# A three-layer image kernel: 5x5 taps in two column phases, another owner for the low part and for the turned lines

## The chip, the cores and the metric

The kernel runs on one core of one Trainium2 chip. Its time is the device time in microseconds (us) of one execution. A core has five engines that run side by side, each with its own queue of instructions: TensorE (PE, matmuls), VectorE (DVE), ScalarE (ACT), GpSimd (POOL) and SyncE (SP), which here issues every DMA. They wait for each other through semaphores. On chip, data lies in SBUF (128 partitions) and in PSUM (eight banks that matmuls write).

## The reference

Input x is (4, 64, 256, 256) in float32. Layer 0 is an attention block and a feed-forward block with depthwise convolutions; layer 1 is a linear attention along rows, one along columns, and a feed-forward block. The parts that matter here:

```python
def _mffn(x, in_w, dw3, dw5, out_w, fW):            # layer 0; x is already normalised
    t = _conv1x1(x, in_w)                            # 64 -> 256 channels
    x1, x2 = (t[:, :192], t[:, 192:])
    d1 = _dwconv(x1, dw3)                            # 3x3 on 192 channels
    x_gate, x1_2 = (d1[:, :128], d1[:, 128:])
    x2 = _dwconv(x2, dw5)                            # 5x5 on 64 channels
    y = gelu(x_gate) * concatenate([x1_2, x2], axis=1)
    y = _conv1x1(y, out_w)                           # 128 -> 64, then an 8x8 patch FFT filter

h = xe + _lin_attn(_ln(xe), row weights)             # layer 1
h = h + _lin_attn(_ln(h.swapaxes(1, 2)), col weights).swapaxes(1, 2)
f = gelu(_ln(h) @ w1.T + b1) @ w2.T + b2
out = moveaxis(h + f, -1, 1)
```

## The kernel before, in words

The kernel is a row of phases with a barrier behind each. Three are touched: `conv_ffn` (layer 0's feed-forward), `line_attention` when it is called for columns, and `ffn` (layer 1's feed-forward). Within a phase each engine has its own written-out loop; nothing is planned at run time, so the order on each queue is the order in the code.

`conv_ffn` works on strips of 8 image rows, 128 strips in all, one per round. A round has ten slots `m`; SP, PE and ACT walk the same slots. One round does this: 1x1 convolutions into the 128 gated channels ("narrow", slots 1, 3, 5) and into the 128 others ("wide", slots 6 and 8, nine strips ahead, `AHEAD`); one "band" per slot; the gate's 3x3 taps as 16 DVE instructions (L1597); GELU on ACT (L1557); the product on DVE (`hidden`, L1607); and for the strip before, `project` (PE slots 3, 4), `copy_y` (ACT), `frequencies` (PE 5, 6), `weigh` (DVE, L1615), `back` (PE 8, 9) and `out` (DVE, L1624). DVE runs the 16 taps with `hidden` behind taps 2 and 4, `weigh` behind 9 and 11, `out` behind 13 and 15.

The 3x3 taps of 64 more channels and the 5x5 taps of the last 64 are the bands. ACT copies the wide result to `wide`, SP stores it to DRAM (`t23`), loads it back as windows (`load_window`, L1362): 6 channels x 20 rows for a 5x5 group, 7 x 18 for a 3x3 group, one padded image row per partition. PE multiplies a window by banded matrices that hold the vertical taps, one matmul of 256 columns for each horizontal tap: five or three (L1461). Each float32 matmul of the code shows as two in the trace. Twenty groups cover 16 rows of output, so a round does ten of them, 82 matmuls in the trace. Two groups share a PSUM bank; ACT copies the pair (`copy_made`, L1546, L1550), SP stores each group to `d23` (L1371), and `load_other` (L1382, slot 4) brings a strip of all 128 channels back for `hidden` of the next round. Windows are loaded up to 11 groups ahead.

`line_attention` for columns needs each line contiguous: POOL copies two lines at a time from `x` to `turned` (L1969), four slots ahead of PE's first use. POOL also squares (L1941) and does the small affine steps.

`ffn` runs 256 tiles of 512 pixels. Two numbers are each split into a rounded high part and a low remainder. For x: DVE's `x_high` (L2332), POOL's `x_low` (L2294), PE's `center`. For the normalised z: DVE's `scale` (L2339) and two casts `z_high` (L2347), POOL's two `z_low` (L2302), then a DMA that stacks them. POOL alternates `x_low(t+1)` and `z_low(t-9)` by explicit waits; DVE's order in a tile is `result`, `x_high`, `scale`, `z_high`.

Of the kernel before, what the change touches and what calls it, by code (L numbers as in the profile page):

```python
# [16 lines left out]

# [13 lines left out]
P = 128  # L31
# [4 lines left out]
PATCH = 8  # L36
# [36 lines left out]
BAND_COLUMNS = max(at + 2 * PATCH * count * taps for _, count, _, at, taps in BAND_GROUPS)  # L73


def band_matrices(dw3, dw5):

    out = np.zeros((P, BAND_COLUMNS), np.float32)  # L80
    kernels = np.concatenate([np.pad(dw3[2 * C:], ((0, 0), (1, 1), (1, 1))), dw5])
    for first, count, rows, at, taps in BAND_GROUPS:
        edge, size = (5 - taps) // 2, 2 * PATCH * count
        for c in range(count):
            for dx in range(taps):
                for dy in range(taps):
                    for y in range(2 * PATCH):
                        out[rows * c + y + dy, at + size * dx + 2 * PATCH * c + y] = kernels[first + c, edge + dy, edge + dx]
    return out
# [1175 lines left out]
def conv_ffn(k, sb):  # L1265
# [14 lines left out]
    n_windows, n_slots, n_groups = HW2 // 16, 10, len(BAND_GROUPS)  # L1280
    AHEAD, TOE, NW, ND = 9, 3, 12, 5
    zeros_sb = sb("zeros", [P, 2 * ZP])
# [1147 lines left out]
```

## Time and profile before

| | us |
|---|---|
| median of 3 runs (10883.64 to 10914.44) | 10886.84 |
| the profiled execution | 10909.07 |
| its span, first to last instruction | 10906.9 |
| PE busy in the span | 9978.9 (91%) |
| DVE busy | 7870.7 (72%) |
| ACT busy | 5455.6 (50%) |
| POOL busy | 3705.5 (34%) |
| conv_ffn's first and last tap | 3616.4 to 7667.4 |
| column attention's first and last result | 8626.4 to 9520.7 |
| ffn's first x_low and last result | 9535.1 to 10902.2 |

Busy shares are means over stages with different limits, so each stage is read by itself. The mean granted TensorE clock is 0.978 of full speed.

### The profile page before, as it was taken

How to read it: one execution, taken by the hardware profiler on the slowest of the kernel's cores; microseconds unless marked ns; L12 is line 12 of the kernel's file. 1: busy time of each engine (PE TensorE's matmuls, PEld its weight loads, DVE VectorE, ACT ScalarE, POOL GpSimd, SP SyncE). 2: the span in 40 equal slices, each digit the busy share in tenths (PEclk: the TensorE clock that was granted, in tenths of full speed). 3: DMA queues.
4: the chain of work that ended last, by engine and by line, in shares of the span. 5: the costliest groups of instructions: out<-in, count | busy, mean ns of one | idle time of the engine just before them, and what ended most of it. 6: DMA issues, size and time to landing. Idle time of an engine off the chain costs nothing. (4 is left out here: it accounts for less than half of the span.)

```text
span 10906.9 us, 165774 instructions
## 1 busy us (share of the span) xinstructions
PE 9978.9 (91%) x56796; PEld 6764.2 (62%) x56796; DVE 7870.7 (72%) x10978; ACT 5455.6 (50%) x9047; POOL 3705.5 (34%) x3206
## 2 busy tenths in 40 slices
PE   8999998999998999999999999999788777788888
PEld 3338995346665666666666666666677677644444
DVE  7772114884443577777777777778799799899999
ACT  6770003667776344444444444443455455466666
POOL 5660000258887000000000000000344566578887
PEclk9999999999999999999999999999899999999999
DMA  5553333579999777777777777776344333377776
GB/s 169 169 165 79 77 77 97 150 206 310 311 312 293 209 211 207 211 211 210 212 210 209 208 214 209 210 210 177 125 161 156 139 140 155 139 186 202 202 202 185
DMA packets 1329059, 2052.53 MB, mean 188 GB/s; under 512 B 92144, under 2 KB 1068400, under 8 KB 1274736
## 3 DMA queue, kind: packets, MB, share of 16 engines
q1 hardware_dynamic: 1328240, 2041.93, 64.8%
q8 instruction: 474, 7.77, 0.3%
q14 instruction: 345, 2.83, 0.1%
HBM read 1194.79 MB, written 779.67 MB: 181 GB/s over the span
## 5 line engine op out<-in xcount | busy, mean ns | idle before, releaser
L1597 DVE SCALAR_TENSOR_TENSOR conv_ffn()_acc<-conv_ffn()_t,all_w,conv_ffn()_acc 128x1024 f32<-128x1024 f32 x2048 | 2510.1, 1276 | 126.4 <-ACT conv_ffn()_acc L1537 126.4
L1461 PE MATMUL psum<-conv_ffn()_win,conv_ffn()_bands 120*96 120x256 f32 (+1 forms) x10496 | 2505.1, 386 | 0.0
L1461 PEld LDWEIGHTS psum<-conv_ffn()_win,conv_ffn()_bands 120*96 120x96 f32 (+1 forms) x10496 | 1709.8, 168 | 809.8 <-issue 366.9
L1941 POOL TENSOR_TENSOR line_attention(row,)_sq<-line_attention(row,)_ct 128x512 f32<-128x512 f32 x256 | 266.0, 1040 | 4659.4 <-ACT line_attention(row,)_ct L1881 4657.4
L648 PE MATMUL psum<-conv_qk,gram()_g 128*128 128x128 f32 x6144 | 756.1, 280 | 10.3 <-DMA gram()_g<-scratch_glob 10.3
L2302 POOL TENSOR_TENSOR ffn()_lo<-ffn()_z,ffn()_stack 64x512 fp32r<-64x512 f32 x512 | 677.4, 1323 | 251.0 <-POOL ffn()_xlo L2294 204.7
L648 PEld LDWEIGHTS psum<-conv_qk,gram()_g 128*128 128x128 f32 x6144 | 707.5, 192 | 29.1 <-DMA gram()_g<-scratch_glob 11.9
L1546 ACT ACTIVATE conv_ffn()_made<-psum 96x512 f32<-96x512 f32 (+1 forms) x576 | 342.5, 595 | 734.7 <-PE psum L1461 734.7
L676 DVE COPY gram()_qk<-psum 128x512 f32<-128x512 f32 x256 | 177.1, 692 | 722.1 <-PE psum L648 722.1
L1029 POOL TENSOR_TENSOR local_branch(True,)_y<-local_branch(True,)_xg,local_branch(True,)_r 128x512 f32<-128x512 f32 x128 | 162.4, 1269 | 1401.8 <-DVE local_branch(True,)_r L998 1401.8
L1472 PE MATMUL psum<-all_w,conv_ffn()_h 128*128 128x64 f32 x4096 | 523.7, 283 | 118.0 <-DVE conv_ffn()_h L1607 114.9
L1615 DVE TENSOR_TENSOR conv_ffn()_f<-psum,freq_w 128x512 f32<-128x512 f32 x256 | 176.9, 691 | 628.8 <-PE psum L1481 628.8
L1472 PEld LDWEIGHTS psum<-all_w,conv_ffn()_h 128*128 128x128 f32 x4096 | 512.0, 200 | 179.9 <-DVE conv_ffn()_h L1607 164.9
L2274 ACT ACTIVATE ffn()_hid<-psum,ffn()_bias 128x1024 f32<-128x1024 f32 x512 | 542.7, 1111 | 80.4 <-PE psum L2225 79.7
L1520 ACT ACTIVATE conv_ffn()_t<-psum 128x434 f32<-128x434 f32 (+1 forms) x768 | 366.5, 529 | 422.3 <-PE psum L1439 419.0
L1563 ACT ACTIVATE conv_ffn()_y<-psum 128x512 f32<-128x512 f32 x256 | 152.8, 597 | 762.9 <-PE psum L1472 762.9
L1529 ACT ACTIVATE conv_ffn()_wide<-psum 128x512 f32<-128x512 f32 x512 | 278.0, 596 | 438.9 <-PE psum L1449 438.9
L2234 PE MATMUL psum<-ffn()_hid,all_w 128*64 128x512 f32 x2048 | 496.0, 605 | 1.3 <-DVE ffn()_o L2357 1.3
L1201 POOL TENSOR_TENSOR project_out()_glo<-project_out()_g,project_out()_ghi 128x1032 fp32r<-128x1032 f32 x128 | 438.1, 3423 | 149.9 <-ACT project_out()_lsplit L1166 149.7
L2347 DVE CAST ffn()_stack<-ffn()_z 64x512 fp32r<-64x512 f32 x512 | 459.8, 898 | 12.3
L755 ACT ACT_TABLE_LOAD x1 | 1.3, 1283 | 906.8 <-PEq L627 906.8
L2339 DVE TENSOR_TENSOR ffn()_z<-ffn()_x,ffn()_spread 128x512 f32<-128x512 f32 x256 | 440.3, 1720 | 18.0 <-DMA ffn()_spread<-scratch_stats 18.0
(318 smaller groups left out, 22283.0 us busy)
## 6 DMA issues: line engine op xcount, KB each, us to landing
scratch_t<-conv_ffn()_wide SPq DMA_DIRECT2D x256, 520.0 KB, 5.7
conv_ffn()_other<-scratch_d SPq DMA_DIRECT2D x128, 1024.0 KB, 11.9
conv_ffn()_zx<-scratch_z SPq DMA_DIRECT2D x256, 325.0 KB, 6.2
conv_ffn()_win<-scratch_t SPq DMA_DIRECT2D x640, 121.9 KB
conv_ffn()_win<-scratch_t SPq DMA_DIRECT2D x576, 128.0 KB
scratch_z<-project_out()_z SPq DMA_DIRECT2D x128, 520.0 KB, 6.4
conv_ffn()_zy<-scratch_z SPq DMA_DIRECT2D x128, 520.0 KB, 8.7
gram()_g<-scratch_glob SPq DMA_DIRECT2D x256, 258.0 KB, 4.0
```

The source lines that it names most:

```text
L648: last = pe.matmul(k.banks[u % NB][:, P * g:P * g + P], g_sb[:, s % NG, row, col + dx:col + dx + P], k.conv_qk[:, dx, :], start=(dx == 0), ...
L1201: pool.tensor_tensor(glo_sb[:, s % ND, :, :], g_sb[:, s % ND, :, :], ghi_sb[:, s % ND, :, :].bitcast(F32), ALU.subtract).then_inc(s_lo, 1)
L1461: last = pe.matmul(ps_toe[p % 2][0:size, W * j:W * j + W], bands_sb[0:count * rows, at + size * dx:at + size * dx + size], win_sb[0:count ...
L1472: last = pe.matmul(ps_y[:, P * g + C * m:P * g + C * m + C], h_sb[:, n_windows * m + 4 * half + g, :, :].rearrange("p y x -> p (y x)"), w( ...
L1520: last = act.activation(t_sb[:, s % 2, q, :, :].rearrange("p r x -> p (r x)")[:, a:b], ps_t[q][:, 0:b - a], ACT.Copy)
L1546: last = act.activation(made_sb[0:sizes[0], p % ND, :, :], ps_toe[p % 2][0:sizes[0], :].rearrange("p (j x) -> p j x", x=W), ACT.Copy)
L1597: dve.scalar_tensor_tensor(acc, window(s, o, t), w("dw3")[:, t:t + 1], acc, ALU.mult, ALU.add).then_inc(s_tap, 1)
L2234: last = pe.matmul(ps_out[C * m:C * m + C, :], w("w2T")[:, C * half:C * half + C], hid_sb[:, n % NG, TILE * m:TILE * m + TILE], start=(hal ...
L2274: act.activation(hid_sb[:, n % NG, :], ps_hid[n % 2].rearrange("p m x -> p (m x)"), ACT.Gelu, bias=bias_sb[:, half:half + 1]).then_inc(s_g ...
L2302: pool.tensor_tensor(lo_sb[image(m), i % NL, :], z_sb[image(m), i % NZ, :], stack_sb[image(m), i % NS, m, :].bitcast(F32), ALU.subtract).t ...
L2339: dve.tensor_tensor(z_sb[:, i % NZ, :], at(x_sb, i, NX), spread_sb[:, i // 4 % NSP, i % 4, :], ALU.mult).then_inc(s_z, 1)
L2347: last = dve.tensor_copy(stack_sb[image(m), i % NS, m, :], z_sb[image(m), i % NZ, :])
```

## The change

Three edits. In `conv_ffn` the 64 channels with 5x5 taps are kept in two column phases (even and odd columns), and channel c shares a DRAM row with channel c + 32. A 5x5 group is now 3 such pairs: 40 half-row pieces per pair (20 rows x 2 phases) give 120 partitions, and one matmul makes both output phases; three column offsets are left, so a group is 2 channels x 3 matmuls of 128 columns instead of 5 of 256. The groups with 3x3 taps keep 3 matmuls of 256 columns. There are 21 groups for 16 rows, eleven and ten slots in turn (`n_slots` 11). In all groups partitions go row first, channel second, so a window or a store takes rows outermost and channels innermost. Each group has a PSUM bank of its own, a copy and a store of its own. ACT writes the two phases apart in `copy_wide` (four activations instead of two) and puts them together again in a new `mix` (64 x 2048 numbers, slot 10). `store_wide` is 3 DMAs instead of 2, `load_other` 3 instead of 1. `AHEAD` goes from 9 to 7, `TOE` from 3 to 2, windows from 12 buffers to 9, made buffers from 5 pairs to 6 singles.

In `line_attention` for columns `turn_block` moves from POOL to ACT, behind `copy_ct` in each slot. In `ffn` `x_high` moves from DVE to ACT (between the two GELUs, two tiles ahead), `x_low` from POOL to DVE in `x_high`'s old place; POOL keeps only `z_low`, without the waits that ordered it against `x_low`.

```diff
 def band_groups():
-    order = [("5", 0), ("5", 1), ("3", 0), ("3", 1), ("5", 2), ("5", 3), ("3", 2), ("3", 3), ("5", 4), ("5", 5),
-             ("5", 6), ("5", 7), ("3", 4), ("3", 5), ("5", 8), ("5", 9), ("3", 6), ("3", 7), ("both", 0), ("3", 8)]
-    for kind, n in order:
-        first, count, rows, taps = {"5": (68 + 6 * n, 6, 20, 5), "3": (7 * n, 7, 18, 3), "both": (63, 5, 20, 5)}[kind]
-        yield first, count, rows, at, taps
-        at += 2 * PATCH * count * taps
+    fives = [("5", 3 * n, min(3, 32 - 3 * n)) for n in range(11)]
+    threes = [("3", first, count) for first, count in zip((0, 7, 14, 21, 28, 34, 40, 46, 52, 58), (7,) * 4 + (6,) * 6)]
+    for kind, first, count in [g for pair in itertools.zip_longest(fives, threes) for g in pair if g]:
+        yield kind, first, count, at
+        at += 3 * 16 * count * (4 if kind == "5" else 1)
...
-    n_windows, n_slots, n_groups = HW2 // 16, 10, len(BAND_GROUPS)
-    AHEAD, TOE, NW, ND = 9, 3, 12, 5
+    n_windows, n_slots, n_groups = HW2 // 16, 11, len(BAND_GROUPS)
+    AHEAD, TOE, NW, ND = 7, 2, 9, 6
...
+    def band_in(r, m):
+        i = n_slots * ((r + TOE) % 2) + m
+        n = n_groups * ((r + TOE) // 2) + i
+        return n if i < n_groups and 0 <= n < n_made else None
...
             def store_wide(s):
-                for q in range(2):
-                    sp.dma_start(padded(s // per_image)[:, at + q:at + q + SR - 1:2, :], wide_sb[:, s % 2, q, :, :]
+                sp.dma_start(threes(t23, b)[:, ZP * at:ZP * (at + SR)],
+                             wide_sb[image(0), s % 2, :, :].rearrange("p r x -> p (r x)")).then_inc(wide_out.sem_of(s), 16)
+                for j in range(2):
+                    sp.dma_start(fives(t23, b).rearrange("c (r j x) -> c r j x", j=2, x=HP)[:, 2 * at:2 * (at + SR), j, :],
+                                 wide_sb[C + 32 * j:C + 32 * j + 32, s % 2, :, :].rearrange("p r (f x) -> p (r f) x", f=2)
                                  ).then_inc(wide_out.sem_of(s), 16)
...
             def load_window(n):
-                sp.dma_start(win_sb[0:count * rows, n % NW, :],
-                             padded(b // bands_per_image)[first:first + count, at:at + rows, :]
-                             ).then_inc(win_in.sem_of(n), 16)
+                if kind == "3":
+                    src = threes(t23, b).rearrange("c (r x) -> c r x", x=ZP)[first:first + count, at + 1:at + 19, :].rearrange("c r x -> r c x")
+                    sp.dma_start(win_sb[0:18 * count, n % NW, :], src).then_inc(win_in.sem_of(n), 16)
+                else:
+                    src = fives(t23, b).rearrange("c (r x) -> c r x", x=ZP)[first:first + count, 2 * at:2 * at + 40, :].rearrange("c r x -> r c x")
+                    sp.dma_start(win_sb[0:40 * count, n % NW, :], src).then_inc(win_in.sem_of(n), 16)
...
             def load_other(s):
+                if s >= 1:
+                    sp.wait_ge(s_mixed, s)
-                sp.dma_start(other_sb[:, s % 2, :, :].rearrange("p r x -> p (r x)"),
-                             d23[s // per_image][:, at:at + SR * W]).then_inc(other_in.sem_of(s), 16)
+                sp.dma_start(other_sb[image(0), s % 2, :, :].rearrange("p r x -> p (r x)"),
+                             threes(d23, s // per_image)[:, at:at + SR * W]).then_inc(other_in.sem_of(s), 16)
+                for j in range(2):
+                    sp.dma_start(phased_sb[C + 32 * j:C + 32 * j + 32, :, :, :].rearrange("p r f x -> p (r f) x"),
...
             def band(n):
-                for dx in range(taps):
-                    x = dx + (5 - taps) // 2
-                    last = pe.matmul(ps_toe[p % 2][0:size, W * j:W * j + W],
-                                     bands_sb[0:count * rows, at + size * dx:at + size * dx + size],
-                                     win_sb[0:count * rows, n % NW, x:x + W], start=(dx == 0), stop=(dx == taps - 1))
+                for j in range(1 if kind == "3" else 2):
+                    for e in range(3):
+                        matrix = slice(at + size * (3 * j + e), at + size * (3 * j + e + 1))
+                        if kind == "3":
+                            last = pe.matmul(out[:, 0:W], bands_sb[0:18 * count, matrix], win[0:18 * count, e + 1:e + 1 + W],
+                                             start=(e == 0), stop=(e == 2))
+                        else:
+                            last = pe.matmul(out[:, HW2 * j:HW2 * j + HW2], bands_sb[0:40 * count, matrix],
+                                             win[0:40 * count, HP * j + e:HP * j + e + HW2], start=(e == 0), stop=(e == 2))
...
+            def mix(s):
+                act.wait_ge(other_in.sem_of(s), other_in.count(s))
+                act.activation(other_sb[image(1), s % 2, :, :].rearrange("p r (x f) -> p r x f", f=2),
+                               phased_sb[image(1), :, :, :], ACT.Copy).then_inc(s_mixed, 1)
...
+                    if cols and 4 * r + j + 4 < 4 * n_units:
+                        turn_block(4 * r + j + 4)
...
-                pool.tensor_tensor(xlo_sb[:, i % NXH, :], at(x_sb, i, NX), xhi_sb[:, i % NXH, :].bitcast(F32), ALU.subtract
+                dve.tensor_tensor(xlo_sb[:, i % NXH, :], at(x_sb, i, NX), xhi_sb[:, i % NXH, :].bitcast(F32), ALU.subtract
-                dve.tensor_copy(xhi_sb[:, i % NXH, :], at(x_sb, i, NX)).then_inc(s_xhi, 1)
+                act.activation(xhi_sb[:, i % NXH, :], at(x_sb, i, NX), ACT.Copy).then_inc(s_xhi, 1)
```

## Rows read from the trace of the kernel before

**Rows 1.** Stretches: length, busy us (instructions) per engine, PE clock, DMA share, GB/s.

```profile
8650.00:9450.00 800.00, 629.75 (x6245) 571.76 (x6243) 757.03 (x1393) 430.62 (x946) 548.97 (x612) 0.99 0.38 148
9600.00:10800.00 1200.00, 1071.78 (x4584) 532.59 (x4582) 1181.63 (x1833) 840.36 (x918) 969.55 (x689) 1.00 0.76 202
4000.00:7000.00 3000.00, 2933.15 (x14480) 1997.29 (x14480) 2266.30 (x2070) 1251.71 (x2021) 0.00 (x0) 0.99 0.76 210
```

**Rows 2.** Order of time, conv_ffn: start, us, instruction, count, [idle before <-releaser].

```profile
5502.45 1.21 DVE L1607 TENSOR_TENSOR conv_ffn()_h<-conv_ffn()_acc,conv_ffn()_other 128x1024 f32<-128x1024 f32 x1
...
5503.72 2.00 PE L1472 MATMUL psum<-all_w,conv_ffn()_h 128*128 128x64 f32 x16 [0.77 <-DVE conv_ffn()_h L1607]
...
5517.01 3.62 PE L1461 MATMUL psum<-conv_ffn()_win,conv_ffn()_bands 126*112 126x256 f32 x16
...
5524.77 1.06 PE L1489 MATMUL psum<-all_w,conv_ffn()_f 128*128 128x128 f32 x8
...
5533.59 1.22 DVE L1607 TENSOR_TENSOR conv_ffn()_h<-conv_ffn()_acc,conv_ffn()_other 128x1024 f32<-128x1024 f32 x1
```

**Rows 3.** Order of time, DVE, last rounds with bands.

```profile
7527.89 1.21 DVE L1607 TENSOR_TENSOR conv_ffn()_h<-conv_ffn()_acc,conv_ffn()_other 128x1024 f32<-128x1024 f32 x1
...
7556.52 1.22 DVE L1607 TENSOR_TENSOR conv_ffn()_h<-conv_ffn()_acc,conv_ffn()_other 128x1024 f32<-128x1024 f32 x1
...
7585.15 1.22 DVE L1607 TENSOR_TENSOR conv_ffn()_h<-conv_ffn()_acc,conv_ffn()_other 128x1024 f32<-128x1024 f32 x1
```

**Rows 4.** Groups, 4000 to 7000 us: count | busy, mean ns | idle <-releaser.

```profile
L1607 DVE TENSOR_TENSOR conv_ffn()_h<-conv_ffn()_acc,conv_ffn()_other 128x1024 f32<-128x1024 f32 x188 | 229.0, 1218 | 27.8 <-DMA conv_ffn()_other<-scratch_d 27.5
...
L1529 ACT ACTIVATE conv_ffn()_wide<-psum 128x512 f32<-128x512 f32 x376 | 204.2, 596 | 299.4 <-PE psum L1449 299.4
...
L1557 ACT ACTIVATE conv_ffn()_acc<-conv_ffn()_acc 128x1024 f32<-128x1024 f32 x188 | 193.0, 1051 | 8.4
...
L1550 ACT ACTIVATE conv_ffn()_made<-psum 80x256 f32<-80x256 f32 x94 | 30.5, 375 | 60.7 <-PE psum L1461 60.7
```

**Rows 5.** One line's instructions over the span, SP: ns min/median/max.

```profile
L1362 SPq DMA_DIRECT2D conv_ffn()_win<-scratch_t x1280: 706/781/3258, 3547.5 to 7547.2; - x183
...
L1392 SPq DMA_DIRECT2D conv_ffn()_x<-scratch_x x512: 583/906/3292, 3645.6 to 7622.2; - x171
```

**Rows 6.** DMA, 4000 to 7000 us.

```profile
DMA packets 566847, 630.63 MB, mean 210 GB/s; under 512 B 30127, under 2 KB 530560, under 8 KB 554624
...
q1 hardware_dynamic: 566656, 628.10, 76.0%
```

**Rows 7.** DMA in column attention, 8800 to 9300 us.

```profile
DMA packets 5149, 74.72 MB, mean 149 GB/s; under 512 B 576, under 2 KB 576, under 8 KB 576
...
scratch_h<-line_attention(col,)_o SPq DMA_DIRECT2D x17, 2048.0 KB, 7.3
```

**Rows 8.** Order of time, one tile of ffn, DVE and POOL.

```profile
10205.47 2.70 POOL L2302 TENSOR_TENSOR ffn()_lo<-ffn()_z,ffn()_stack 64x512 fp32r<-64x512 f32 x2 [0.85 <-POOL ffn()_xlo L2294]
...
10206.96 1.76 DVE L2339 TENSOR_TENSOR ffn()_z<-ffn()_x,ffn()_spread 128x512 f32<-128x512 f32 x1
...
10208.24 1.60 POOL L2294 TENSOR_TENSOR ffn()_xlo<-ffn()_x,ffn()_xhi 128x512 fp32r<-128x512 f32 x1
...
10208.75 1.81 DVE L2347 CAST ffn()_stack<-ffn()_z 64x512 fp32r<-64x512 f32 x2
...
10210.69 2.71 POOL L2302 TENSOR_TENSOR ffn()_lo<-ffn()_z,ffn()_stack 64x512 fp32r<-64x512 f32 x2 [0.85 <-POOL ffn()_xlo L2294]
```

**Rows 9.** One line's instructions over the span, ffn's scale.

```profile
L2339 DVE TENSOR_TENSOR ffn()_z<-ffn()_x,ffn()_spread x256: 692/1760/1779, 9560.3 to 10883.6; 128x512 f32<-128x512 f32 x128
```

**Rows 10.** One line's instructions, attention by rows and by columns.

```profile
L2079 DVE SCALAR_TENSOR_TENSOR line_attention(row,)_o<-psum,all_w,line_attention(row,)_x x512: 465/474/486, 7743.0 to 8564.4; 128x256 f32<-128x256 f32 x171
...
L2079 DVE SCALAR_TENSOR_TENSOR line_attention(col,)_o<-psum,all_w,e_attention(col,)_turned x512: 614/641/675, 8626.4 to 9520.7; 128x256 f32<-128x256 f32 x171
...
L2034 DVE TENSOR_TENSOR line_attention(col,)_kr<-line_attention(col,)_kq,ine_attention(col,)_rstd x64: 292/1036/1049, 8599.1 to 9491.5; 128x128 f32<-128x128 f32 x64
```

More of the change, by code:

```diff
@@ L16 @@
 from contextlib import ExitStack
+import itertools
 import numpy as np
@@ L76, in band_matrices @@
 def band_matrices(dw3, dw5):
     out = np.zeros((P, BAND_COLUMNS), np.float32)
[L81 to L84, printed above, removed]
-            for dx in range(taps):
-                for dy in range(taps):
-                    for y in range(2 * PATCH):
-                        out[rows * c + y + dy, at + size * dx + 2 * PATCH * c + y] = kernels[first + c, edge + dy, edge + dx]
+    for kind, first, count, at in BAND_GROUPS:
+        size = (16 if kind == "3" else 32) * count
+        if kind == "3":
+            for c, dx, dy, y in itertools.product(range(count), range(3), range(3), range(16)):
+                out[count * (y + dy) + c, at + size * dx + count * y + c] = dw3[2 * C + first + c, dy, dx]
+        else:
+            for j, c, e, dy, y, into, of in itertools.product(range(2), range(count), range(3), range(5), range(16),
+                                                              range(2), range(2)):
+                dx = 2 * e + into - of
+                if 0 <= dx < 5:
+                    out[count * (2 * (y + dy) + into) + c, at + size * (3 * j + e) + count * (2 * y + of) + c] = \
+                        dw5[first + c + 32 * j, dy, dx]
@@ L1297, in conv_ffn @@
     x_in, stored = Slots(k.sem, "x", 3, per=4), Slots(k.sem, "stored", 3, per=2)
-    wide_out, win_in, made_out = Slots(k.sem, "wide", 2, per=2), Slots(k.sem, "win", NW), Slots(k.sem, "made", ND, per=2)
-    other_in = Slots(k.sem, "other", 2)
-    (s_bands, s_zero, s_edge, s_t, s_tc, s_first, s_tap, s_toe, s_made, s_gelu, s_h, s_y, s_yc, s_f, s_fw, s_back, s_o) = [
-        k.sem(n) for n in ("bands", "zero", "edge", "t", "tc", "first", "tap", "toe", "made", "gelu", "h", "y", "yc", "f",
+    wide_out, win_in, made_out = Slots(k.sem, "wide", 2, per=3), Slots(k.sem, "win", NW), Slots(k.sem, "made", ND)
+    other_in = Slots(k.sem, "other", 2, per=3)
+    (s_mixed, s_bands, s_zero, s_edge, s_t, s_tc, s_first, s_tap, s_toe, s_made, s_gelu, s_h, s_y, s_yc, s_f, s_fw, s_back, s_o) = [
+        k.sem(n) for n in ("mixed", "bands", "zero", "edge", "t", "tc", "first", "tap", "toe", "made", "gelu", "h", "y", "yc", "f",
                            "fw", "back", "o")]
@@ L1573, in _ @@
                         copy_narrow(r + 1, m // 2)
-                    if m % 2 == 1 and 0 <= n < n_made:
-                        copy_made(n // 2)
+                    if band_in(r, m) is not None:
+                        copy_made(band_in(r, m))
                     if r >= 1 and m in (3, 4):
@@ L2283, in _ @@
                     gelu(b, 0)
+                if t + 2 < n_tiles:
+                    x_high(t + 2)
+                if b >= 0:
                     gelu(b, 1)
@@ L2359, in result @@
                 last.then_inc(s_o, 1)
-            x_high(0)
+            x_low(0)
             for t in range(n_tiles + LAG + 1):
@@ L2365, in _ @@
                 if t + 1 < n_tiles:
-                    x_high(t + 1)
+                    x_low(t + 1)
                 if 0 <= t - Z_LAG < n_tiles:
```

181 lines of the change are left out of this document (97 added, 84 removed).

## The prediction

> **What bounds the kernel now.** I read the busy time by stretch first, then order of time inside each touched phase, then waits and the DMA view. The page's mean shares don't help: the change touches three phases with three different limits.
>
> In conv_ffn [rows 1] PE is busy 2933 of 3000 us, DVE 2266, ACT 1252, POOL 0. DVE's `hidden` ran 188 times, so 94 rounds of 31.9 us [rows 4]. PE isn't simply saturated, though: an undisturbed round takes 31.1 us (5502.45 to 5533.59), and in it PE's `project` waits 0.77 us for `hidden` [rows 2]. What closes is a loop over two engines: `hidden` -> PE's slots 3 to 8, up to `back` -> DVE's `out`, four taps and more, `hidden`. The last rounds prove it. From 7527.89 on there are no wide expansions, and the round is 28.6 us; in the next one the bands of slots 0 to 2 are missing as well, and it is 28.6 again [rows 3]. So work in slots 3 to 8 counts, work in 9, 0, 1, 2 doesn't as long as PE has slack.
>
> Close behind stands the queue of SP and the DMA engines. 32 issues go through SP in 31.9 us. An x load takes 0.58 us at best and 0.91 in the median, a window 0.71 at best and 0.78 in the median [rows 5], with maxima over 3 us: SP is often held back from behind. `hidden` waits 27.5 us in 3000 for its DMA [rows 4]. Yet the DMA engines are only 76% busy on average [rows 6]. The small packets say why: in column attention 34 issues leave 576 of them, 17 each [rows 7]; here 94 x 32 issues leave 30127, 10 each [rows 6]. The 12 issues of a round that are shaped like those of rows 7 would leave 16 each, which leaves (320 - 192) / 20 = 6.4 for a window or a store. They seem to run on six or seven of the sixteen engines.
>
> In ffn a tile takes 5.22 us (10205.47 to 10210.69, [rows 8]), with DVE 98% and POOL 81% busy [rows 1]. But DVE is mostly blocked: `scale` takes 1.76 us where it can take 0.69 [rows 9], and ends as POOL's `z_low` ends; two casts take 1.81 us and start beside an `x_low` that takes 1.60 [rows 8]. DVE and POOL pass one resource to and fro. In column attention DVE is busy 757 of 800 us, POOL 549 [rows 1].
>
> **conv_ffn, PE.** 16 instructions of 256 columns take 3.62 us, 0.216 us each; 8 of 128 columns take 1.06 us, (1.06 - 0.28) / 7 = 0.111 us each [rows 2] (0.28 us is the length of a single one). A round has 82 of the first kind now, 17.7 us. After: eleven groups x 12 x 0.111 and ten x 6 x 0.216 for two rounds, so 13.8 us a round: 3.9 less. In slots 4 to 8, inside the loop, it was 42 instructions, 9.1 us; after, five groups of 1.3 us, 6.6 us: 2.5 less. PE's full round comes to 31.1 - 0.8 - 3.9 = 26.4 us, DVE's work to 16 taps and six others, 24 to 25 us by 2266 / 94 = 24.1 [rows 1]; the loop is the longest at 31.1 - 2.5 = 28.6 us. An average round was 0.8 us over the undisturbed one; I keep 0.6 of that: 29.2 us, 2.7 less than 31.9. Bounds: 27.2 us (3.9 and the jitter gone) and 31.9 (nothing). Over some 120 full rounds: 320 us.
>
> **conv_ffn, ACT.** 13.3 us a round now (1252 / 94). Copies of bands: 10.5 of 0.375 instead of 3.0 us, +0.9. Four more activations in `copy_wide`: 4 x 0.5 to 0.6, +2.2 (a 128x512 takes 0.596; half the partitions save nothing). `mix`, 2048 numbers per partition: twice the 1.05 us of a GELU over 1024, 2.1 [rows 4]. ACT comes to 18.5 of 29.2 us, hidden by PE and DVE. It is in order, though: `mix` stands ahead of the next round's GELU. `back` to GELU has about 9 us; the copies, slot 10 and `mix` take 6. If `mix` waits for its load, `hidden` is late. A band also waits for the copy of the band two before it, where it had two pairs. Price if this cover is gone: up to 1.5 us a round.
>
> **conv_ffn, SP and DMA.** 36 issues a round instead of 32: half a window, half a store, one wide store, two loads of `other`. At 0.71 us each that is 25.6 us, under the loop; at today's 1.0 it is 36. Rows: a wide store of 1040-byte rows becomes one of 8320 and 1024 of 520; 1024 rows of 512 bytes replace 64 of 8 KB. That is about 1000 packets more a round. A packet costs 0.76 x 16 x 31.9 / 6030 = 0.064 us on average, so at most 4 us on each of the sixteen. Load of the busiest engines now, by bytes: windows and stores (20 of some 113 KB) are 2.3 of 6.7 MB, 35% of 388 us on 6.4 engines, 21 us, and the rest 16 us: more than a round. With rows outermost (16, 18, 32 or 40, not 6 or 7) the stores should spread like those of rows 7. Busiest engine: 37 us if nothing spreads, 25 plus up to 4 if everything does; I take 28, near the second, since issues with 64 and 128 outermost are the ones that spread. The measure overstates, as 37 us fit into a round of 31.9, so 28 is under the loop. SP then isn't held back and stays near its 25.6.
>
> The Trainium skill (DMA: Bandwidth & Descriptors, section "Why a DMA increments its semaphore by 16 and not by 1") says that an issue is cut over the largest number up to 16 that divides the outermost counts of both sides. By it windows and stores ran on 6 or 7 engines, which the 6.4 of rows 6 agrees with, and would run on 9 or 10 and on 16; the busiest engine would then come to 27 to 31 us by the same measure, and the sum would be the same.
>
> The `other` load is issued in slot 4 and needed by `mix` in slot 10, some 17 us later; that covers its landing if SP isn't late. Prologue: two pre-rounds fewer, against ACT's new wait for the zero edges and longer wide copies; I take 0, bounds -25 and +20.
>
> **ffn.** After, the shared resource carries POOL's two `z_low` (1.32 each), DVE's `x_low` (two SBUF inputs like `scale`; 0.69), `scale` 0.69 and two casts 0.84; POOL's `x_low`, 1.27 alone, is gone and so is DVE's `x_high`. Replayed in order: `z_low` starts at 0; `x_low` gets in at 1.3 and ends at 1.9; the second `z_low` ends at 3.0; `scale` at 3.6; casts at 4.4; next `z_low` at 4.55. PE's busy time is 1072 / 230 = 4.66 us a tile [rows 1], part of it waiting inside; ACT's is 3.65 plus about 0.58 for `x_high` (a 128x512 copy, 0.596 in rows 4): 4.25. Three engines close together cost something: 4.7 us. 0.52 x 256 = 135 us less. Bounds: 4.45 (-195) and 5.1 (-30).
>
> The Trainium skill (SBUF — State Buffer, section "Who interferes with whom") has the rule: a DVE instruction in a two-port mode, or with two SBUF inputs, and a POOL instruction exclude each other for whole instructions. It speaks against `x_low` on DVE, which still needs the port, while ACT never does; rows 8 agree, and the replay above gives 4.55 with it.
>
> **Column attention.** DVE's result takes 641 ns against 474 by rows, never under 614: that is the strided write, and stays. `kr` takes 1036 where 292 is possible [rows 10]: a block by POOL, and gone if POOL is free; on the other side POOL's squares will meet other instructions instead, and ACT gets 4 x 0.6 us a unit ahead of `exp`, for which DVE waits. Bounds: -48 (64 x 0.74) and +38 (64 x 0.6); I take -15.
>
> **Sum.** Against the profiled execution: 10909 - 320 - 135 - 15 = 10439 us. The median of the runs is 22 us under that execution: 10415 us.
>
> **Rivals.** (A) SP's queue becomes the bound. If an issue keeps costing 1.0 us whatever its engines do, 36 cost 36 us: +4.1 us a round, +525; with -150 elsewhere 11,260. It decides from 31.9 / 36 = 0.89 us per issue. For it: SP is full already. Against: an x load at 0.58 shows what one costs when nothing pushes back. (B) The DMA load stays where it is: the busiest engines are no lighter or the small rows eat it up, and rounds stay at 31.9. Then only the other 150 come: 10,735. For it: `hidden` waits for DMAs already, 6.7 MB a round must go in less time. (C) ACT's order: `mix`, the shorter distance between band and copy, and made buffers of six singles cost 1 to 1.5 us a round: 30.5 us, 10,570. (D) Better: jitter goes and the loop runs at 28 us, ffn at 4.5: 10,220.
>
> **Chances.** Forecast (10,330 to 10,500) 0.48; C 0.20; B 0.14; A 0.08; D 0.10. Range for 8 in 10: 10,270 to 10,760. A measurement of this kernel tells 0.3%, 33 us, from nothing. Faster 0.89, same 0.03, slower 0.08.
>
> **What would show it.** `hidden` to `hidden` 28.6 to 29.5 us; a 5x5 group at 1.3 us; windows near 0.71 us on SP; fewer than 1 us a round of waits for `other`; `mix` at 2.1 us without a long idle before it; ffn tiles 4.55 to 4.8 us apart with `scale` still over 0.69; column attention's first to last result within 40 us of 894. Rounds of 31 us and more with SP full would be A or B; idle of PE ended by ACT's copies would be C.

## The result and the profile after

| | before | after |
|---|---|---|
| median of 4 runs, us | 10889.19 (10883.64 to 10914.44) | 10552.25 (10539.01 to 10558.14) |
| ratio, 95% interval | | 0.9685 [0.9667, 0.9702] |
| first to last tap of conv_ffn, us | 4051.0 | 3884.1 |
| last tap to ffn's first `scale`, us | 1892.9 | 1839.0 |
| first to last result of ffn, us | 1320.0 | 1192.1 |

The changed kernel is 337 us faster; 474 had been forecast. The three stages give 167, 54 and 128 us.

The stretches of the changed kernel, conv_ffn first, then column attention and ffn (they answer to [rows 1]): length, busy us per engine in the order PE, PEld, DVE, ACT, POOL, then PE clock, DMA share, GB/s.

```profile
4000.00:7000.00 3000.00, 2853.22 (x16541) 2112.53 (x16540) 2367.13 (x2165) 1810.62 (x3103) 0.00 (x0) 0.94 0.90 220
8480.00:9280.00 800.00, 691.58 (x6603) 603.90 (x6602) 690.29 (x1478) 640.39 (x1227) 329.83 (x408) 1.00 0.39 153
9400.00:10500.00 1100.00, 1095.53 (x4668) 536.94 (x4664) 903.40 (x1865) 960.72 (x1164) 623.75 (x468) 1.00 0.84 222
```

The granted clock in conv_ffn is 0.94, where it was 0.99. The groups of that stretch (answering to [rows 4]): count | busy, mean ns | idle before.

```profile
L1654 DVE TENSOR_TENSOR conv_ffn()_h<-conv_ffn()_acc,conv_ffn()_other 128x1024 f32<-128x1024 f32 x196 | 238.2, 1216 | 0.0
...
L1516 PE MATMUL psum<-all_w,conv_ffn()_h 128*128 128x64 f32 x3136 | 454.4, 307 | 116.7 <-DVE conv_ffn()_h L1654 116.7
...
L1582 ACT ACTIVATE conv_ffn()_other<-conv_ffn()_phased 64x2048 f32<-64x2048 f32 x98 | 207.8, 2120 | 2.4
...
L1598 ACT ACTIVATE conv_ffn()_made<-psum 96x256 f32<-96x256 f32 (+2 forms) x1034 | 385.1, 378 | 553.1 <-PE psum L1506 342.8 <-PE psum L1503 199.0 <-DMA scratch_d<-conv_ffn()_made 1.3
```

`hidden` ran 196 times, 98 rounds of 30.6 us; it waits for nothing now, its DMA included. `project` on PE waits 116.7 us for `hidden`, 1.2 us a round, and its matmuls take 307 ns on average (279 before). In order of time one sees why (start, us, instruction, count, [idle before]):

```profile
5515.12 3.26 PE L1516 MATMUL psum<-all_w,conv_ffn()_h 128*128 128x64 f32 x16 [2.10 <-DVE conv_ffn()_h L1654]
5520.79 3.52 PE L1516 MATMUL psum<-all_w,conv_ffn()_h 128*128 128x64 f32 x16
...
5550.27 2.00 PE L1516 MATMUL psum<-all_w,conv_ffn()_h 128*128 128x64 f32 x16 [0.26 <-DVE conv_ffn()_h L1654]
5553.43 1.89 PE L1516 MATMUL psum<-all_w,conv_ffn()_h 128*128 128x64 f32 x16
```

The same sixteen matmuls take 3.26 to 3.52 us in one round and 1.89 to 2.00 in the next. Stretches of these two rounds, columns as above:

```profile
5511.00:5513.00 2.00, 2.00 (x10) 0.98 (x6) 2.00 (x3) 0.99 (x3) 0.00 (x0) 1.00 0.94 201
5513.00:5515.00 2.00, 0.03 (x1) 0.00 (x0) 2.00 (x3) 0.38 (x1) 0.00 (x0) 1.00 0.68 157
5515.00:5517.00 2.00, 1.88 (x11) 1.88 (x11) 2.00 (x3) 0.00 (x0) 0.00 (x0) 0.65 0.81 275
5517.00:5528.00 11.00, 11.00 (x44) 9.18 (x44) 4.05 (x4) 2.52 (x5) 0.00 (x0) 0.50 1.00 234
...
5550.00:5578.00 28.00, 26.50 (x163) 19.16 (x162) 23.48 (x23) 18.62 (x32) 0.00 (x0) 1.00 0.96 233
```

PE stands idle from 5513 to 5515 (0.03 of 2.00 us busy); behind that the clock is at 0.50, the 1.2 GHz level, for 13.7 us, while PE is busy nearly all the time. The round that starts at 5550, behind a wait of 0.26 us, runs at 1.00. The two kinds of round alternate by the program: 21 groups go eleven and ten to a round, so every second round has one band less ahead of `project`, and PE waits 2.09 us there. Of 118 full rounds the 59 behind such a wait take 30.3 us (30 of them), 31.9 to 33.5 (9) or 35.2 (20), 32.25 on average; the other 59 take 28.6. In the first group the clock stood at 0.50 for 3.4 us, in the last for 13.7; why it stays low so much longer in some rounds no run shows.

SP's issues in the changed kernel, 4000 to 7000 us (ns min/median/max; they answer to [rows 5]). The four lines are the windows of 5x5 groups, their stores, the x loads and the half-row `store_wide`.

```profile
L1384 SPq DMA_DIRECT2D conv_ffn()_win<-scratch_t x541: 783/801/2471, 4001.0 to 6997.9; - x181
...
L1395 SPq DMA_DIRECT2D scratch_d<-conv_ffn()_made x541: 542/562/1611, 4001.9 to 6998.7; - x181
...
L1421 SPq DMA_DIRECT2D conv_ffn()_x<-scratch_x x394: 578/617/2762, 3999.1 to 6992.7; - x197
...
L1366 SPq DMA_DIRECT2D scratch_t<-conv_ffn()_wide x196: 317/1297/2647, 4013.0 to 6971.3; - x196
```

The DMA view of the same stretch (it answers to [rows 6]):

```profile
DMA packets 711898, 659.15 MB, mean 220 GB/s; under 512 B 49974, under 2 KB 674036, under 8 KB 699124
...
q1 hardware_dynamic: 711668, 656.13, 89.2%
```

x loads fell from 0.91 to 0.62 us in the median, stores to 0.56. Windows did not fall to 0.71: they take 0.80.

The next lines are DVE in column attention (they answer to [rows 10]), then one tile of ffn (it answers to [rows 8, 9]):

```profile
L2075 DVE SCALAR_TENSOR_TENSOR line_attention(col,)_kq<-line_attention(col,)_lin,line_attention(col,)_exp 128x256 f32<-128x256 f32 x59 | 25.7, 436 | 87.5 <-ACT line_attention(col,)_exp L1951 87.5
...
L2081 DVE TENSOR_TENSOR line_attention(col,)_kr<-line_attention(col,)_kq,ine_attention(col,)_rstd 128x128 f32<-128x128 f32 x59 | 17.2, 292 | 2.0
```

```profile
10205.12 1.11 DVE L2376 TENSOR_TENSOR ffn()_xlo<-ffn()_x,ffn()_xhi 128x512 fp32r<-128x512 f32 x1
10206.16 0.68 DVE L2384 TENSOR_TENSOR ffn()_z<-ffn()_x,ffn()_spread 128x512 f32<-128x512 f32 x1
10206.87 0.86 DVE L2392 CAST ffn()_stack<-ffn()_z 64x512 fp32r<-64x512 f32 x2
...
10207.81 2.64 POOL L2353 TENSOR_TENSOR ffn()_lo<-ffn()_z,ffn()_stack 64x512 fp32r<-64x512 f32 x2 [2.12 <-DVE ffn()_stack L2392]
```

### The profile page after: what moved, and what is told of

The parts are those of the page before. It is cut to its first block and busy times, and to the rows that moved or that the text cites. A ratio compares the mean times of both kernels' runs of the same rounds, so it can differ in the third digit from the quotient of the medians.

```text
span 10553.0 us, 172939 instructions
## 1 busy us (share of the span) xinstructions
PE 9722.9 (92%) x58588; PEld 6783.8 (64%) x58588; DVE 7438.7 (70%) x10978; ACT 6438.1 (61%) x10839; POOL 3044.5 (29%) x2693
## 5 line engine op out<-in xcount | busy, mean ns | idle before, releaser
L1506 PEld LDWEIGHTS psum<-conv_ffn()_win,conv_ffn()_bands 120*96 120x96 f32 x8448 | 1041.0, 171 | 227.4 <-issue 194.7
L1506 PE MATMUL psum<-conv_ffn()_win,conv_ffn()_bands 120*96 120x128 f32 x8448 | 1140.1, 287 | 10.7 <-DMA conv_ffn()_win<-scratch_t 10.7
L1503 PE MATMUL psum<-conv_ffn()_win,conv_ffn()_bands 108*96 108x256 f32 (+1 forms) x3840 | 990.3, 394 | 26.0 <-ACT conv_ffn()_made L1598 26.0
L1598 ACT ACTIVATE conv_ffn()_made<-psum 96x256 f32<-96x256 f32 (+2 forms) x1344 | 500.7, 378 | 749.2 <-PE psum L1506 457.5
L1503 PEld LDWEIGHTS psum<-conv_ffn()_win,conv_ffn()_bands 108*96 108x96 f32 (+1 forms) x3840 | 627.1, 173 | 368.9 <-issue 238.1
L1516 PE MATMUL psum<-all_w,conv_ffn()_h 128*128 128x64 f32 x4096 | 600.9, 310 | 173.2 <-DVE conv_ffn()_h L1654 170.9
L1516 PEld LDWEIGHTS psum<-all_w,conv_ffn()_h 128*128 128x128 f32 x4096 | 585.9, 226 | 219.8 <-DVE conv_ffn()_h L1654 211.7
L2321 ACT ACTIVATE ffn()_hid<-psum,ffn()_bias 128x1024 f32<-128x1024 f32 x512 | 569.3, 1115 | 59.3 <-PE psum L2272 58.5
L1478 PE MATMUL psum<-conv_ffn()_zx,all_w 64*128 64x434 f32 (+1 forms) x1536 | 406.8, 607 | 20.7 <-ACT conv_ffn()_t L1563 20.7
```

The costliest lines, as they stand in the source:

```text
L1478: last = pe.matmul(ps_t[q][:, 0:b - a], w("ffn_in01", image(q)), zx_sb[image(q), s % 2, :, :].rearrange("p r x -> p (r x)")[:, a:b], start ...
L1503: last = pe.matmul(out[:, 0:W], bands_sb[0:18 * count, matrix], win[0:18 * count, e + 1:e + 1 + W], start=(e == 0), stop=(e == 2))
L1506: last = pe.matmul(out[:, HW2 * j:HW2 * j + HW2], bands_sb[0:40 * count, matrix], win[0:40 * count, HP * j + e:HP * j + e + HW2], start=(e ...
L1516: last = pe.matmul(ps_y[:, P * g + C * m:P * g + C * m + C], h_sb[:, n_windows * m + 4 * half + g, :, :].rearrange("p y x -> p (y x)"), w( ...
L1598: act.activation(made_sb[0:size, n % ND, :], ps_toe[n % 2][0:size, 0:W], ACT.Copy).then_inc(s_made, 1)
L2321: act.activation(hid_sb[:, n % NG, :], ps_hid[n % 2].rearrange("p m x -> p (m x)"), ACT.Gelu, bias=bias_sb[:, half:half + 1]).then_inc(s_g ...
```

## The experiments

There are twelve kernels. Times are medians; the ratios are to the kernel before, run on the same chip, with 95% intervals.

**One phase at a time.** Each kernel has one of the three changed functions, the rest as before.

> The kernel before with the new conv_ffn alone; column attention and ffn as they were. Theory: the three phases add up, and conv_ffn gave 170 us (last tap 7667 to 7497): 10,720 us. Rival (the edits outside also help or hurt it, or its end shifts the start of what follows): more than 25 us away from 10,720.

> The kernel before with the new ffn alone. Theory: 256 tiles x (5.16 - 4.66) us = 128 to 130 us less than before: 10,760 us, with `scale` at 0.69 us in the median. Rival (part of the ffn's gain came from what went ahead of it): under 100 us.

> The kernel before with the column lines turned on ACT alone. Theory: POOL no longer holds the port for 1.12 us four times a unit; DVE's `kq`, `kr`, `low` and `gm` give back 2.0 us a unit and about 1.0 us of it is lost again as DVE waits for `exp`, which stands behind a turned block of 1.08 us on ACT: 64 units, 50 us less, 10,840 us. Rival (noise between executions): within 20 us of before.

Against 10897.3 us: conv_ffn alone 10732.2 (0.9848 [0.9834, 0.9861]), ffn alone 10768.1 (0.9878 [0.9864, 0.9891]), column attention alone 10849.5 (0.9951 [0.9938, 0.9965]): 165 + 129 + 48 = 342 us, where all three together gave 337. The phases add up, and each can be explained by itself.

**The clock.** Extra matmuls, whose result nobody reads, fill PE's wait in every second round. The first run has eight of them as below, the second has four.

```diff
                     if r >= 1:
+                        if m == 3 and r % 2 == 0:
+                            pe.wait_ge(s_yc, 2 * (r - 1))
+                            for _ in range(8):
+                                pe.matmul(ps_y[0:96, 0:W], bands_sb[0:120, 0:96], bands_sb[0:120, 0:W],
+                                          start=True, stop=True)
                         if m in (3, 4):
                             project(r - 1, m - 3)
```

> The changed kernel, with eight extra matmuls of 256 columns (8 x 0.216 = 1.7 us) ahead of `project` in every second round, the one in which PE waits 2.09 us for `hidden`; they write PSUM columns that `project` overwrites. Theory (clock): the round is 28.6 us at the full clock, as the loop says; in the 59 rounds that begin with the 2.09 us wait the granted clock falls to 0.5 behind the wait and the round takes 32.25 us on average. Without the idle stretch it stays at 1.00: every round 28.6 us, 59 x 3.65 = 215 us less, 10,335 us. Rival (the clock falls by the density of short matmuls and weight loads, not by the gap): still alternating 28.6 and 32, 10,550 us or more. Rival (the extra matmuls delay `project`): 28.6 + 0 to 0.5 us, at most 10,370.

> As the run with eight extra matmuls, but with four of them (the eight took 3.62 us and held `project` back by 1.3 us in every second round: 29.8 us there against 28.5 in the other). Four take 1.8 us and end inside the wait of 2.09 us. Theory (clock): all rounds 28.6 us at a granted clock of 1.00, 59 x 3.65 = 215 us under the changed kernel: 10,335 us. Rival (a rest of idle of 0.3 us still lowers the clock in some rounds, or DMA stalls of 1 us a round turn up behind the faster rounds): 10,380 to 10,450.

Eight: 10417.8 us (0.9559 [0.9546, 0.9572]); four: 10430.7 (0.9564 [0.9550, 0.9579]). The stretch of the run with eight, then of the run with four:

```profile
4000.00:7000.00 3000.00, 2936.72 (x17960) 2169.93 (x17961) 2456.50 (x2246) 1870.25 (x3216) 0.00 (x0) 1.00 0.93 228
```

```profile
4000.00:7000.00 3000.00, 2858.10 (x17444) 2094.11 (x17444) 2444.42 (x2233) 1853.41 (x3199) 0.00 (x0) 1.00 0.92 227
```

More matmuls, less time: the clock goes from 0.94 to 1.00, and 135 and 122 us are gained. The density of short matmuls did not lower it, the gap did. But 215 us had been expected. With eight that was in part my count: each `matmul` on these f32 operands shows as two instructions, so eight took 3.62 us, overran the wait and made rounds of 28.6 and 29.7 us in turn (medians). The run with eight, in order of time:

```profile
4145.70 3.62 PE L1551 MATMUL psum<-conv_ffn()_bands 120*96 120x256 f32 x16
4149.15 1.90 PE L1516 MATMUL psum<-all_w,conv_ffn()_h 128*128 128x64 f32 x16
```

With four (1.89 us) nothing overran, and rounds still averaged 29.4 us; 26 of 118 were at 28.6. Their made copies show a new wait (the changed kernel had 1.3 us there):

```profile
L1603 ACT ACTIVATE conv_ffn()_made<-psum 96x256 f32<-96x256 f32 (+2 forms) x1067 | 393.3, 377 | 657.0 <-DMA scratch_d<-conv_ffn()_made 469.3 <-PE psum L1506 124.1 <-PE psum L1503 57.5
```

So a second floor stands at some 29.3 us, in the transfers or in the queue that issues them.

**Row-first partitions undone.** Windows and stores of the changed kernel in channel-first order; the band matrices are permuted with them.

```diff
-src = fives(t23, b).rearrange("c (r x) -> c r x", x=ZP)[first:first + count, 2 * at:2 * at + 40, :].rearrange("c r x -> r c x")
+src = fives(t23, b).rearrange("c (r x) -> c r x", x=ZP)[first:first + count, 2 * at:2 * at + 40, :]
...
-out[count * (2 * (y + dy) + into) + c, at + size * (3 * j + e) + count * (2 * y + of) + c]
+out[40 * c + 2 * (y + dy) + into, at + size * (3 * j + e) + 32 * c + 2 * y + of]
```

> The changed kernel with windows and stores in channel-first order as before (outermost counts of 3, 6 or 7 instead of 16 to 40; the band matrices' rows and columns go with it). Theory as in the prediction: such transfers run on six or seven of sixteen engines, the busiest engines' load is 37 us a round by the measure that overstates, SP's queue is held back, rounds of 32 to 34 us: 10,750 to 11,000 us, and windows on SP well over 0.9 us. Rival (the spread over engines is worth nothing, the loop over PE and DVE bounds): 10,550 us.

11898.7 us (1.0905 [1.0889, 1.0922]). The direction is that of the theory, the size well over it: rounds of 41 us. I had kept "six or seven engines", but a 5x5 group now has three channels outermost, so eleven of the 21 groups should go over fewer still. The smallest packets, counted as in the prediction, say so. With 16 for each of the 1094 other issues of the stretch, a window or store leaves (24490 - 1094 x 16) / 1528 = 4.6 here, where the kernel before had 6.4; if the 3x3 groups kept their 6.4, 2.9 are left for a 5x5 group. In the changed kernel, with row-first partitions, it is (49974 - 1473 x 16) / 2065 = 12.8. These are estimates from packet counts. The run's DMA view, its stretch, and its stores on SP:

```profile
DMA packets 514387, 488.84 MB, mean 163 GB/s; under 512 B 24490, under 2 KB 486185, under 8 KB 504873
```

```profile
4000.00:7000.00 3000.00, 2426.23 (x12257) 1699.12 (x12255) 1761.86 (x1605) 1328.58 (x2296) 0.00 (x0) 0.83 0.64 163
```

```profile
L1392 SPq DMA_DIRECT2D scratch_d<-conv_ffn()_made x364: 734/1340/3299, 4005.3 to 6995.8; - x182
...
L1395 SPq DMA_DIRECT2D scratch_d<-conv_ffn()_made x400: 557/863/3198, 4008.3 to 6999.2; - x134
```

SP is 95% busy with issues of 1.09 us on average (0.76 in the changed kernel), although the DMA share is only 0.64. So the transfers hold SP up, and SP the rounds. That a few full engines stand behind the mean of sixteen is inferred from the packets; the load of a single engine is not in the traces. The row-first order is worth 1,346 us to this kernel; without it the two-phase matmuls would be a loss.

**The loop.** These runs change where PE issues `back`, in slot 9 and then in slot 8, in the changed kernel and in the one before. The run on slot 9:

```diff
                 for m in range(n_slots):
+                    if m == 9 and r >= 1:
+                        back(r - 1, 1)
                     if band_in(r, m) is not None:
                         band(band_in(r, m))
...
-                        elif m in (8, 9):
-                            back(r - 1, m - 8)
+                        elif m == 8:
+                            back(r - 1, 0)
```

> The changed kernel with one order changed: in slot 9 PE issues the second half of `back` ahead of that slot's band. It takes one band (1.35 to 1.4 us) out of the loop project -> back -> DVE -> hidden, 28.6 us to 27.2, while PE's own work stays (27.7 and 26.5 us in the two kinds of round, 27.1 on average). Theory (loop bounds, clock follows the gap): PE's wait for `hidden` shrinks to 0.7 us or less every second round, the clock stays near 1.00, rounds 27.2 to 27.6 us: 10,180 to 10,230 us. Rival (the loop closes over something else, or the freed time meets ACT's `mix` or SP's queue): rounds stay over 28.3, over 10,330 us.

> The kernel before with the same order change in slot 9 (second half of `back` ahead of the band). Theory (loop of 31.1 us bounds the round before): the loop loses 1.08 us (five matmuls of 0.216 us), PE's own work is 30.3 us: rounds of 31.7 us become 30.6 to 30.9, 100 to 140 us less, 10,760 to 10,800 us. Rival (SP and DMA bound the rounds before, 32 issues at 1.0 us): within 30 us of before.

Changed kernel 10446.1 us (0.9578 [0.9563, 0.9592]); kernel before 10899.5 against 10903.7 (0.9999 [0.9989, 1.0009]). Both expectations had the loop wrong: undisturbed rounds stayed at 28.6 us. DVE waits 1.75 us for the first half of `back` and runs without a gap from there to `hidden`; slot 9 lies outside the loop, as the prediction had it. What the changed kernel gained is clock. PE's wait fell from 2.09 to 1.43 us, 31 of 118 full rounds had a stretch below full clock instead of 59, and the mean clock from 3600 to 7500 us rose from 0.93 to 0.97. Behind 2.09 us it had fallen every time; behind the shorter wait it fell in 27 of 56 rounds. The next two runs make the same edit in slot 8, in both kernels, each with an edit in another phase:

> The changed kernel with two orders changed. In conv_ffn PE issues the first half of `back` ahead of slot 8's band and wide expansion (slot 9, changed before, turned out not to lie in the loop: DVE waits 1.75 us for the first half and runs without a gap from there to `hidden`). It takes 1.4 + 1.1 us out of the loop: 26.1 us; PE's own work is 27.1. In column attention ACT takes a turned block after `exp`, not ahead of it. Theory for conv_ffn (a DMA floor stands behind the loop: with the clock at 1.00 the runs with extra matmuls came to 29.3 us a round at 0.92 to 0.93 DMA share, copies of bands waiting for free `made` buffers): 29.2 to 29.4 us a round, -120 us. Rival (only loop and clock count): 27.2 us, -390 us. Column attention: DVE waits 1.5 us a unit for `exp`; up to 1.0 us of it goes, 64 units, -30 to -60 us; rival: the turned blocks come too late for PE instead, no change. In all 10,370 to 10,400 by the DMA floor, 10,110 by the rival.

> The kernel before with two edits in two phases. conv_ffn: first half of `back` ahead of slot 8's band and wide expansion. Theory of the prediction (loop of 31.1 us bounds, PE's work 30.3): rounds of 31.7 become 30.4 to 30.7, 125 to 160 us less, first to last tap 3,900 us. Rival (the transfers of the kernel before, on few engines, bound the round at 31 us): under 50 us less. ffn: the new ffn with `x_low` put back on POOL (`x_high` stays on ACT). Theory (POOL and DVE exclude each other by instruction; POOL's 3.9 us and DVE's 1.5 us meet): tiles of 4.95 to 5.1 us, so at most 50 of the 129 us come. Rival (it was DVE's own work that counted): tiles of 4.7 us, all 129 us.

Changed kernel 10439.2 us (0.9585 [0.9570, 0.9599]). The shortest full round is now 27.9 us instead of 28.6, so this edit does touch the loop; but 2.5 us had been taken out of it, and what closes at 27.9 was not followed up. The average is 29.4 to 29.6, as the floor theory said, and the copies of bands wait 589.7 us for the store of a made buffer:

```profile
L1600 ACT ACTIVATE conv_ffn()_made<-psum 96x256 f32<-96x256 f32 (+2 forms) x1069 | 394.0, 378 | 733.5 <-DMA scratch_d<-conv_ffn()_made 589.7 <-PE psum L1506 75.9 <-PE psum L1503 62.7
```

The kernel before had its shortest round go from 31.1 to 30.3 us and its average from 31.9 to 31.7 only. That is not clear of noise: the three other runs with the old taps and bands have 31.7 to 31.8. Part of the time moved into a DMA wait (27.5 us before):

```profile
L1609 DVE TENSOR_TENSOR conv_ffn()_h<-conv_ffn()_acc,conv_ffn()_other 128x1024 f32<-128x1024 f32 x188 | 229.3, 1220 | 63.1 <-DMA conv_ffn()_other<-scratch_d 62.8
```

First to last tap took 4025 us where 3900 had been expected. The second floor is SP's queue: in both kernels SP is 94% busy, with 0.94 us an issue and 0.04 us from one issue to the next, and 32 x 0.98 = 31.5 us. So the kernel before stood at two floors, 31.1 and 31.5 us, little more than a per cent apart.

In column attention ACT took `turn_block` behind its `kq` steps. DVE's wait for `exp` shrank from 87.5 to 31.0 us in a stretch of 800, but `kq` is back at 1050 ns, beside POOL's squares again. From first to last result the stage takes 843.8 us, where it took 844.1. This is the rival, no change, with another cause than the one named:

```profile
L2077 DVE SCALAR_TENSOR_TENSOR line_attention(col,)_kq<-line_attention(col,)_lin,line_attention(col,)_exp 128x256 f32<-128x256 f32 x58 | 60.9, 1050 | 31.0 <-ACT line_attention(col,)_exp L1953 31.0
```

In ffn, `x_low` on POOL with `x_high` on ACT (the kernel before with slot 8 changed) took 1247.8 us from first to last result, 4.87 a tile: 72 of the 128 us come from `x_high` leaving DVE, more than the theory gave. All told that kernel has 10815.7 us (0.9926 [0.9910, 0.9943]).

**SP's queue or the DMA engines.** The next run, with `back` in slot 8 and the new order in column attention, leaves out three of the four rows of most x loads. Its output is therefore not the reference's; it serves for timing alone.

```diff
+n = QR if s < 3 else 1
-sp.dma_start(x_sb[image(m), s % 3, q:SR - 1 + q:2, :],
-             src[:, q, r:r + QR, HW2 * m:HW2 * m + HW2]).then_inc(x_in.sem_of(s), 16)
+sp.dma_start(x_sb[image(m), s % 3, q:2 * n + q - 1:2, :],
+             src[:, q, r:r + n, HW2 * m:HW2 * m + HW2]).then_inc(x_in.sem_of(s), 16)
```

> The reordered changed kernel of this call, with two further edits. conv_ffn: from the fourth strip on, each of the four loads of x brings one row of four (the sum is taken with old rows elsewhere): same 36 issues, 0.375 of 6.73 MB and 768 of some 7,270 packets less a round. Theory (DMA engines' floor of 29.3 us): 10% fewer packets give 26.4 us, so PE's 27.1 us bounds: 27.2 to 27.7 us a round, 200 to 260 us under the reordered kernel. Rival (SP's 36 issues bound, each at its own price): no change. ffn: `x_high` back on DVE, `x_low` stays there. Theory (PE bounds at 4.66 us, DVE has 0.9 us free): 4.66 to 4.75 us a tile, under 25 us more; rival (the shared port bounds: 0.42 more on DVE adds up): 4.9 to 5.0 us, 60 to 90 us more.

10363.5 us (0.9511 [0.9496, 0.9525]). Rounds take 28.6 to 28.7 us: less than half of what the engine theory asked, more than the queue theory allowed. SP was still 93% busy, since a smaller load is also issued in less time: 0.60 us on average instead of 0.80. Over all 36 issues that is 0.740 instead of 0.763 us, 0.8 us a round, the whole gain. This speaks for SP's queue; but with fewer bytes it can't exclude the engines. In ffn `x_high` on DVE cost 29 us (first to last result 1220.9): each of the two edits in ffn alone brings more than half, because PE bounds when both are in. The last run takes issues off SP and leaves the bytes. Beside the lines shown, `load_x` and `store` themselves are moved to ACT:

```diff
 (act)
                         copy_y(r - 1, m - 3)
+                    if m == 4 and 0 <= r < n_strips:
+                        load_x(r)
+                    if m == 5 and 0 <= r - 2 < n_strips:
+                        store(r - 2)
 (sp)
-                    if m == 5 and 0 <= r < n_strips:
-                        load_x(r)
-                    if m == 6 and 0 <= r - 2 < n_strips:
-                        store(r - 2)
```

> The reordered changed kernel (10,439 us) with the four loads of x and the two stores of a round issued from ACT's queue, in its slots 4 and 5, where it idles; same transfers, same bytes, 30 issues a round left on SP instead of 36. Open after the run with smaller loads of x (28.6 instead of 29.3 us a round, SP still 94% busy): whether SP's queue or the DMA engines close the round behind the loop. Theory (SP's queue: 36 issues at 0.81 us are 29.3 us): 30 issues are 24.4 us, the loop of 27.8 us bounds, 28.0 to 28.4 us a round, 120 to 160 us less, 10,280 to 10,320 us, the best of all. Rival (the DMA engines at 0.92 of their time): the same rounds of 29.3 us, 10,440 us, DMA share 0.92, SP's issues no longer back to back. Second rival (ACT's six issues, 4 us in order, hold up `copy_narrow` or the bands' copies): slower than 10,440.

10288.5 us (0.9437 [0.9422, 0.9453]), the best of all: 264 us under the changed kernel, 151 under the same kernel with these issues on SP. Its stretch, and the copies of bands:

```profile
4000.00:7000.00 3000.00, 2878.57 (x17784) 2101.16 (x17780) 2553.36 (x2331) 1941.08 (x3335) 0.00 (x0) 1.00 0.95 237
```

```profile
L1581 ACT ACTIVATE conv_ffn()_made<-psum 96x256 f32<-96x256 f32 (+2 forms) x1112 | 410.1, 380 | 296.7 <-PE psum L1487 147.3 <-PE psum L1484 112.2 <-DMA scratch_d<-conv_ffn()_made 22.2
```

The same bytes in less time, at 237 GB/s and a share of 0.95; the wait for made buffers is gone (589.7 to 22.2 us), rounds are 28.3 us, and SP is 82% busy where it had been 93% with 0.04 us between most issues. SP's queue was the second floor, not the DMA engines. The six transfers also got a DMA queue of their own here (q10 beside q1); what that alone is worth was not tried.

## Why the prediction was right, and where it was off

10552 lies in the range, 137 us over the forecast, next to rival C's 10,570 but not by C's mechanism.

**conv_ffn, PE: the loop right, the average wrong.** Forecast: loop 28.6 us, average 29.2. Measured: every undisturbed round 28.6, average 30.4 from tap to tap (30.6 in the stretch shown). The step that failed is "An average round was 0.8 us over the undisturbed one; I keep 0.6 of that": it came to 1.8. I carried the irregularity over as a constant and did not ask what it was made of, nor where PE's new slack (3.9 us of work less a round, and one band less in every second) would lie: in one piece of 2.09 us ahead of `project`, at the price of the clock. The trace of the kernel before has the same thing: 21 of 116 full rounds had a stretch at the 1.2 GHz level, all behind waits of 1.0 to 2.1 us for `hidden`, and they hold 47 of the 86 us over 31.1 us a round. With the gap filled the average was 29.4 us, close to the forecast's 29.2; that it was not 28.6 is SP's queue.

**conv_ffn, what bounded before.** "In it the loop closes" holds for the undisturbed round, but the slot-8 run shows that shortening it by itself would have bought at most 0.2 us of 31.9. The change worked because it moved both floors; had it left the partitions channel first, it would have lost 995 us (11898.7 against 10903.7).

**conv_ffn, SP and DMA: direction right, size off.** Forecast 25.6 us of SP at 0.71 an issue. SP was 89% busy from 4000 to 7000 us with 3537 issues: 0.76 us each, 27.3 us for 36, as windows take 0.80 and the half-row `store_wide` 1.30. With at least 0.04 us between issues that is 29 us, about the loop's 28.6. Neither A nor B came, since the clock had already made the average round 30.4 us; but this is the floor of 29.3 us that the faster kernels met. The spread over engines by rows outermost was the right reason. The prediction's rule of the Trainium skill (DMA: Bandwidth & Descriptors, section "Why a DMA increments its semaphore by 16 and not by 1") fits the channel-first run as well: by it a group of three channels goes over three engines, and the packets gave 2.9. My estimate from six or seven was 32 to 34 us, the run took 41.

**conv_ffn, ACT: right.** `mix` takes 2.12 us after 2.4 us of waiting in 98 rounds, copies 0.378, ACT 18.5 us a round; PE waits at most 0.4 us a round for a band's copy. C's mechanism did not show, so that 10552 lies near C's time is chance. Its six single made buffers are waited for only in the faster kernels (469.3 and 589.7 us in 3000), and no more once SP has 30 issues; more buffers were not tried.

**ffn: right, for half the reason.** Forecast 135 us, measured 128 to 129; tiles are 4.66 us apart. But `scale` was to stay over 0.69 us and is at 0.68 in the median, and it is `x_low` that waits: 1.10 us on average, where 0.69 was forecast. The order settled with POOL behind DVE's casts, and PE, 1095.53 of 1100 us busy, is what bounds. Two slips of 2 us in the forecast don't matter: 0.52 x 256 is 133, and 10439 - 22 is 10417.

**Column attention: right sign, at the bound.** Forecast 15 us, bound 48, measured 48 to 50 (894 to 844 us from first to last result). `kr` fell from 1036 to 292 ns, as the bound had it, and `kq` from 1062 to 436, which I had not counted. The reordered kernel's `kq` at 1050 ns beside POOL's squares agrees with the rule that a DVE instruction with two SBUF inputs and a POOL instruction that reads SBUF exclude each other (the Trainium skill, SBUF — State Buffer, section "Who interferes with whom"). Against that DVE's wait for `exp` grew from 29.2 us in 800 to 87.5: the turned copy takes 1.08 us on ACT, not the 0.6 I assumed.

## What to carry to other kernels

When a change frees an engine inside a loop, find out where its slack will lie, not only how much there is: one idle stretch of 2.09 us in every second round made those rounds 3.65 us longer through the clock. Ask the same of the irregularity in the kernel before: more than half of it lay in rounds with the clock down. When two floors stand close, an experiment that moves only one of them shows nothing; look for the second before pricing the first. Count issues per queue as a resource of its own, at the median of each shape and not at the shortest of one, and read a DMA share of 0.64 or 0.76 as a mean that may hide full engines.

## What the runs showed of the hardware

- TensorE's clock stayed at 1.00 in the rounds of the changed kernel in which PE waited 0.26 us; behind each of the 59 waits of 2.09 us and more it ran at the 1.2 GHz level for 3.4 to 13.7 us, though PE was then busy. Waits of 1.4 to 1.8 us in the slot-9 run were followed by such a stretch in 27 of 56 rounds. In the kernel before it was 21 of 33 rounds with a wait over 1 us (one of 2.09 us was not), and none of the 30 with a wait near 0.77 us.
- Extra matmuls of no use made the kernel 135 us faster.
- A copy on ACT of 128 x 512 numbers takes 1.08 us when it reads them with a stride (`turn_block`), 0.60 to 0.62 in order, from PSUM or SBUF.
- One issue on SP takes 0.56 us in the median (96 rows of 1 KB out), 0.80 (120 rows in), 1.30 (512 half rows); the shortest took 0.54, 0.78 and 0.32. Six issues moved to ACT's queue (x loads 0.64 us each in the median) let the same DMA engines move 237 GB/s instead of 227.
